# An RWKV-style layer with a quantised feed-forward part: the step reordered, seven loop bodies written out

## Chip, cores, metric

One core of a Trainium2 chip runs the whole kernel. The metric is device time in microseconds, the median of the runs; less is better.

## What is computed

The input `x` (4, 1024, 256) is layer-normalised, and two branches read the result: a linear attention with a state that decays (RWKV-6), and a feed-forward part whose operands are rounded to a 4-bit grid in blocks of 16. The output is their sum with `x`:

```python
xn = _layernorm(x, axis=-1)
x = x + _L0_attn_ref(xn, ...) + _L0_ffn_ref(xn, ...)

# attention, per head:
y = ri @ (S + uh[:, None] * kv)      # uh: the bonus
S = di[:, None] * S + kv
# afterwards: group norm of y, times silu(g), times Wo

# feed-forward: fp4_linear quantises both operands
gate = fp4_linear(x, w_gate); y = fp4_linear(x, w_up)
h = jax.nn.silu(gate) * y
return fp4_linear(h, w_down)
```

## The kernel before

Time is cut into 8 chunks of 128 rows (`CHUNKS`), all four batches at once; one chunk is a step. Each engine has its instruction stream written out by hand, and semaphores order the streams. A step has two parts: `front(step)` makes the projections of this chunk and finishes the last one (group norm, output projection, half of its feed-forward part), and `levels(step)` makes the attention inside the chunk by seven doubling levels, with the other half of the feed-forward part between the levels. After the last step `finish` does what is left. Step 0 also quantises the weights. TensorE's stream is written out for all steps; VectorE, ScalarE, GpSimd and SyncE run steps 2 to 6 in a loop (`Fori`).

Names that matter here:

- A level `n` on TensorE (`level`, L380, matmuls L413; the last one L396 and L403) multiplies rescaled queries and keys into `pair[1 - n % 2]`. VectorE's `rescale` (L1042) prepares queries and keys together for the next level, `keep_level` copies a level's result out.
- Feed-forward unit `u` (two for each of four batches): `gate_up` (L348), twelve matmuls into the one buffer `gu`; `silu` on ScalarE; `ffn_product` (L993) on VectorE reads `gu`, and only then may the next `gate_up` start. After two units `ffn_scale`, `ffn_round` (VectorE) and `scale_hidden` (GpSimd) quantise the row; `hidden_transposes` (L362) turns it on TensorE, `hidden` copies it out, `down` (L373) multiplies it, `add_down` (L1023) adds the result and frees `ft` for the transposes of the next row.
- The bonus (L598) is a matmul of ones into `pair[0]`; `bon` (L1197) copies it out, and level 1 waits for that copy.
- `recurrence` (L447): for each of 8 blocks the state's part (L459), then four small matmuls (L463). For the lower 64 positions it takes `near` with all 128 rows times `vlow`, whose lower half is `v` and whose upper half is zero; for the upper 64 it takes `far`, 128 rows, times `vv`. Its result goes to `y_bonus`, `y_stats` and the group norm.
- `head_stats` (L949) and `head_xn` make the layer norm of the next chunk, inside `levels`.

Of the kernel before, what the change touches and what calls it, by code (L numbers as in the profile page):

```python
# [41 lines left out]
KEPT = 3  # L42
KT = -(-I // P)
# [72 lines left out]
def build(nc, x, vecs, w_lora, b_lora, td_a, td_b, w_proj, w_gu, w_dn, ident, masks, head_ones, out):  # L116
    with ExitStack() as ctx:
# [22 lines left out]
        xl = sb("xl", [P, B, C])  # L140
# [26 lines left out]
        vlow = sb("vlow", [P, HBS, 2, HS])  # L167
# [11 lines left out]
        fo = sb("fo", [P, B, C])  # L179
# [22 lines left out]
        s_xl, s_store = sem("s_xl"), sem("s_store")  # L202
# [4 lines left out]
        s_gu, s_trh, s_dn, s_wt = sem("s_gu"), sem("s_trh"), sem("s_dn"), sem("s_wt")  # L207

        s_res, s_xnt, s_lh, s_xqt, s_tdh, s_dec = sem("s_res"), sem("s_xnt"), sem("s_lh"), sem("s_xqt"), sem("s_tdh"), sem("s_dec")
# [49 lines left out]
        def _(sp):  # L259
            def load(step):  # L260

                if later(step):
                    sp.wait_ge(s_res, before(step))
                    sp.wait_ge(s_xn, before(step))
                sp.dma_start(xl[:], x_v[step]).then_inc(s_xl, 16)
# [30 lines left out]
            store(0)  # L296
            with sp.Fori(2, CHUNKS - 1) as step:
                load(step + 1)
                store(step - 1)
            store(CHUNKS - 2)  # L300
            store(CHUNKS - 1)
# [4 lines left out]
        def _(pe):  # L306
# [41 lines left out]
            def gate_up(step, u):  # L348
                b, hh = u // 2, u % 2
                if u == 0:  # L350
# [3 lines left out]
                terms = [(k, xs, ws) for k in range(HALVES) for xs, ws in ((xqt_hi, wgu_hi), (xqt_hi, wgu_lo), (xqt_lo, wgu_hi))]  # L354
                for part in range(2):
                    c0 = part * I + hh * HI
                    for n, (k, xs, ws) in enumerate(terms):
                        mm = pe.matmul(gu[:, part * 512:part * 512 + HI], xs[:, k, b * L:(b + 1) * L], ws[:, k, c0:c0 + HI],  # L358
                                       start=(n == 0), stop=(n == len(terms) - 1))
                mm.then_inc(s_gu, 1)  # L360
# [19 lines left out]
            def level(step, n):  # L380
# [9 lines left out]
                if n == 1:  # L390
                    pe.wait_ge(s_bon, through(step))
# [55 lines left out]
            def recurrence(step, more=True):  # L447

                pe.wait_ge(s_keep, through(step, KEPT))
                pe.wait_ge(s_up, through(step, 7))  # L450
                if later(step):
                    pe.wait_ge(s_state, before(step))
                for hb in range(HBS):
                    if hb == HBS // 2 and more:
                        head_transposes(step + 1)
                    h, b = hb // B, hb % B
                    to, n = pair[0][:, hb * P:(hb + 1) * P], b * HALVES + h
                    for t in (slice(0, HS), slice(HS, L)):
                        pe.matmul(to[t], rr[:, hb, t], state[:, hb, :], start=True, stop=False)  # L459
                    for q in range(2):  # L460
                        for t in (slice(0, HS), slice(HS, L)):
                            keys, values = (far, vv) if t.start else (near, vlow)
                            mm = pe.matmul(to[t, q * HS:(q + 1) * HS], keys[:, q * HBS + hb, :], values[:, n, q], start=False, stop=(q == 1))  # L463
                mm.then_inc(s_ymm, 1)

            def front(step, tail=True):

                prev = step - 1
                if tail:
                    recurrence(prev)  # L470
# [24 lines left out]
                if tail:  # L495
                    down(prev, 1)
# [10 lines left out]
                if tail:  # L507
                    gate_up(prev, 5)
# [15 lines left out]
                if tail:  # L524
                    hidden_transposes(prev, 2)
# [28 lines left out]
                if tail:  # L554
                    pe.wait_ge(s_mix, before(step, 5) + 4)
                    output_projection(prev)
                    gate_up(prev, 7)
                pe.wait_ge(s_v, through(step))
                mix(G_MIX, pair[0])
                if not tail:  # L560
# [12 lines left out]
            def finish(step):  # L573

                recurrence(step, more=False)
                down(step, 0)
                gate_up(step, 4)
# [12 lines left out]
            def levels(step, more=True, tail=True):  # L590
# [14 lines left out]
                gate_up(step, 1)  # L605
                level(step, 3)
                gate_up(step, 2)
                level(step, 4)
                gate_up(step, 3)
                level(step, 5)  # L610
                if tail:
                    down(step - 1, 3)
                level(step, 6)
                if not tail:
# [3 lines left out]
                hidden_transposes(step, 0)  # L618
# [16 lines left out]
        def _(act):  # L635
# [16 lines left out]
            def head_xn(step):  # L652
                act.wait_ge(s_lnr, through(step))
                if later(step):
                    act.wait_ge(s_txn, before(step))
                    act.wait_ge(s_xqn, before(step))
                for b in range(B):
                    ins = act.activation(xn[:, b, :], xl[:, b, :], ACT.Identity, bias=lns[:, 2, b:b + 1], scale=lns[:, 3, b:b + 1])
# [29 lines left out]

            def weight_copy(g):
# [13 lines left out]
            def silu(step, u):  # L703
                act.wait_ge(s_gu, before(step, 8) + u + 1)
# [44 lines left out]
            def front(step, tail=True):  # L749
                prev = step - 1  # L750
                if tail:

                    act.wait_ge(s_ymm, through(prev))
# [31 lines left out]
                if tail:  # L785
                    hidden(prev, 2)
# [5 lines left out]
                for h in range(HALVES):  # L792
                    act.activation(ee[:, h, :].rearrange("p (t n) -> p t n", t=2), pair[1][:].rearrange("p (t h n) -> p h t n", t=2, h=HALVES)[:, h], ACT.Exp,
                                   bias=vec[:, TD_MIU + h:TD_MIU + h + 1]).then_inc(act_own, act_did.one())
                act.wait_ge(act_own, act_did.total())
# [5 lines left out]
                if tail:  # L801
                    affine(prev)
                    head_abs(step)
                    silu(prev, 6)
                act.wait_ge(s_vmm, through(step))
# [4 lines left out]
                act.copy(vlow[0:HS], pair[0][0:HS].rearrange("p (n q j) -> p n q j", q=2, j=HS)).then_inc(act_own, act_did.one())  # L810
# [5 lines left out]

                act.wait_ge(s_xl, through(step, 16))
                if later(step):
                    act.wait_ge(s_att, before(step))
                act.copy(fo[:], xl[:]).then_inc(s_res, 1)  # L820
# [14 lines left out]
            def finish(step):  # L835
                silu(step, 4)
# [10 lines left out]
            def levels(step, more=True, tail=True):  # L847
                silu(step, 0)
                silu(step, 1)
                hidden_abs(step, 0)  # L850
                silu(step, 2)
                keep_block(step, 4)
                silu(step, 3)
                keep_block(step, 5)
                keep_far(step)
                if not tail:
                    weight_copy(GU_GROUPS)
                    weight_copy(GU_GROUPS + 1)
                if more:
                    head_xn(step + 1)  # L860
                hidden_abs(step, 1)
                hidden(step, 0)
                if more:
                    head_xnt(step + 1)
# [10 lines left out]
            with act.Fori(2, CHUNKS - 1) as step:  # L875
# [10 lines left out]
        def _(v):  # L886
# [62 lines left out]
            def head_stats(step):  # L949
                v.wait_ge(s_xl, through(step, 16))  # L950
                for b in range(B):
                    v.bn_stats(lnst[:, b, :], xl[:, b, :]).then_inc(dve_own, dve_did.one())
# [40 lines left out]
            def ffn_product(step, u):  # L993

                v.wait_ge(s_sg, before(step, 8) + u + 1)
                if u >= 4 or later(step):
# [5 lines left out]
            def ffn_scale(step, b):  # L1002
# [6 lines left out]
                v.reciprocal(sc[:, 1, :], sc[:, 0, :]).then_inc(dve_own, dve_did.one())  # L1009
                v.wait_ge(dve_own, dve_did.total())  # L1010
                normalise(row_blocks(b), row_blocks(b), sc[:, 1, :], 6.0 * BELOW).then_inc(s_hnorm, 1)
# [11 lines left out]
            def add_down(step, b):  # L1023
                v.wait_ge(s_dn, before(step, 4) + b + 1)
                v.wait_ge(s_res, through(step))
                to = fo if b < B - 1 else ot
# [15 lines left out]
            def rescale(step, n):  # L1042
# [9 lines left out]
                v.tensor_tensor(odd_even, odd_even, bcast(over, m), ALU.mult).then_inc(s_up, 1)  # L1052

# [43 lines left out]
            def add_attention(step):  # L1097
# [5 lines left out]
                v.tensor_tensor(ot, pair[1][:].rearrange("p (b c) -> p b c", b=B), fo[:], ALU.add).then_inc(s_att, 1)  # L1103

            def front(step, tail=True):
                prev = step - 1
                if not tail:
                    shift_mix(step)
                if not tail:
                    weight_piece(0)  # L1110
                    weight_piece(1)
                if tail:
                    y_bonus(prev)
                    shift_mix(step)
                    add_down(prev, 0)
                    y_stats(prev)
                    ffn_product(prev, 4)

                    v.wait_ge(s_kv, through(prev))
                    v.wait_ge(s_sdec, through(prev))  # L1120
                    for q in range(2):
# [286 lines left out]
```

## Time and profile before

| | us |
|---|---|
| median of three runs | 770.0 (760.86 to 773.11) |
| the profiled execution, time | 768.44 |
| the same execution, span of the trace | 766.6 |
| TensorE busy in the span | 645.3 (84%) |
| VectorE busy | 572.0 (75%) |
| ScalarE busy | 299.9 (39%) |
| GpSimd busy | 270.5 (35%) |

Shares are of the span. Busy time of TensorE counts a matmul until its modelled end, so matmuls overlap in it; a gap in its row is real idle time. In a view in order of time, the bracket at a row's end tells how long the engine stood idle before it and which instruction ended that. PEld is the loading of weights into TensorE. The granted clock is 1.00 at TensorE's higher level (2.4 GHz) and 0.50 at its lower one (1.2 GHz). The form `128*64` before the operands is the part of the array that an instruction takes: rows by columns.

### The profile page before, as it was taken

The page shows a single profiled execution, that of the slowest core. Times are in us where ns is not written, and L with a number is a line of the kernel's source. Part 1 is how long each engine was busy: PE and PEld are TensorE (multiplying, and loading weights), DVE is VectorE, ACT ScalarE, POOL GpSimd, SP SyncE. Part 2 cuts the span into 40 slices and gives each one's busy share as a digit, 9 for nine tenths or more (in the row PEclk, how much of TensorE's full clock was granted, in tenths as well). Part 3 has the DMA queues.
Part 4 walks back from the last instruction along what each step waited for, and adds up shares of the span by engine and source line. Part 5 has one row for each costly group of instructions (what it writes and reads, how often), then busy time and mean ns, then how long its engine had stood idle before and what let it go on. Part 6 is the DMA issues. An engine that isn't in the chain of part 4 may idle for free.

```text
span 766.6 us, 16990 instructions
## 1 busy us (share of the span) xinstructions
PE 645.3 (84%) x7002; PEld 473.5 (62%) x7002; DVE 572.0 (75%) x925; ACT 299.9 (39%) x492; POOL 270.5 (35%) x166
## 2 busy tenths in 40 slices
PE   0386769898998989898998989898898989899876
PEld 0143657467856667567756677467766577567754
DVE  1799775787878786887767787787767787778743
ACT  1134045442625335433525236342625335342411
POOL 2466214531363314531362314531353313631140
PEclk9978679999999999999999999999999999999998
DMA  6100000000000000000000000000000000000000
GB/s 197 59 0 28 2 2 1 1 27 3 29 1 0 29 28 3 1 28 3 29 0 1 29 2 29 1 27 3 29 0 1 28 3 29 1 1 3 29 1 27
DMA packets 14080, 13.74 MB, mean 18 GB/s; under 512 B 2048, under 2 KB 13760, under 8 KB 14016
## 3 DMA queue, kind: packets, MB, share of 16 engines
q1 hardware_dynamic: 14016, 12.76, 5.2%
q8 instruction: 55, 0.90, 0.5%
q14 instruction: 9, 0.07, 0.0%
HBM read 8.56 MB, written 4.19 MB: 17 GB/s over the span
## 4 chain that ended last, share of the span: by engine, by line
PE 46%; DVE 24%; issue 14%; POOL 6%; ACT 6%; SPq 2%; DMA 1%; DVEq 0%; ACTq 0%; POOLq 0%
PE ft L377 11%; PE gu L358 10%; DVE xx L986 5%; PE pair L413 4%; POOL xx L1272 3%; PE pair L344 3%; PE pair L492 3%; PE ft L370 3%; DVE hsc L1007 2%; PE pair L459 2%; PE pair L463 2%; DVE hv L1000 2%; DVE dt L1036 2%; POOL xv L1253 2%; PE pair L333 1%
## 5 line engine op out<-in xcount | busy, mean ns | idle before, releaser
L358 PE MATMUL gu<-wgu_hi,xqt_hi 128*128 128x352 f32 x256 | 91.3, 357 | 21.7 <-DVE hv L1000 20.5
L1278 POOL TENSOR_TENSOR raw<-hv,hsc 128x704 f32<-128x704 f32 x32 | 44.4, 1387 | 181.5 <-DVE hv L904 181.5
L377 PE MATMUL ft<-wdn,raw 128*128 128x256 f32 (+1 forms) x384 | 98.7, 400 | 4.5 <-ACT raw L732 4.4
L1272 POOL TENSOR_TENSOR xx<-xx,xnt 128x1024 f32<-128x1024 f32 x32 | 70.2, 2194 | 87.1 <-DVE xx L986 87.1
L344 PE MATMUL pair<-xx,wproj 128*128 128x512 f32 x192 | 91.2, 620 | 4.5 <-POOL xx L1272 4.5
L986 DVE SCALAR_TENSOR_TENSOR xx<-pair,vec,dxt 128x512 f32<-128x512 f32 x80 | 55.5, 744 | 52.3 <-PE pair L333 52.3
L377 PEld LDWEIGHTS ft<-wdn,raw 128*128 128x128 f32 (+1 forms) x384 | 70.0, 194 | 27.3 <-issue 14.3
L358 PE MATMUL gu<-wgu_lo,xqt_hi 128*128 128x352 f32 x256 | 84.0, 328 | 0.0
L358 PE MATMUL gu<-wgu_hi,xqt_lo 128*128 128x352 f32 x256 | 84.0, 328 | 0.0
L711 ACT ACTIVATE sg<-gu 128x352 f32<-128x352 f32 x64 | 29.6, 462 | 138.1 <-PE gu L358 138.0
L1052 DVE TENSOR_TENSOR rk_all<-rk_all,dt 128x1024 f32<-128x1024 f32 x56 | 73.1, 1305 | 10.5 <-PE pair L403 6.9
L413 PE MATMUL pair<-rk_all 64*64 64x32 f32 x3072 | 56.1, 223 | 20.2 <-DVE bon L1197 11.5
L344 PEld LDWEIGHTS pair<-xx,wproj 128*128 128x128 f32 x192 | 35.9, 197 | 59.4 <-issue 59.4
L358 PEld LDWEIGHTS gu<-wgu_hi,xqt_hi 128*128 128x128 f32 x256 | 49.4, 193 | 33.5 <-DVE hv L1000 25.0
L413 PEld LDWEIGHTS pair<-rk_all 64*64 64x64 f32 x3072 | 51.0, 138 | 29.7 <-issue 17.8
L358 PEld LDWEIGHTS gu<-wgu_lo,xqt_hi 128*128 128x128 f32 x256 | 49.5, 193 | 0.2
L1000 DVE TENSOR_TENSOR hv<-gu,sg 128x352 f32<-128x352 f32 x64 | 33.4, 522 | 21.4 <-ACT sg L711 21.4
L358 PEld LDWEIGHTS gu<-wgu_hi,xqt_lo 128*128 128x128 f32 x256 | 49.4, 193 | 0.0
L719 ACT ACTIVATE hmg<-hv 128x704 bf16<-128x704 f32 x32 | 25.3, 791 | 54.2 <-DVE hv L898 54.2
L731 ACT COPY raw<-ft 128x640 f32<-128x640 f32 x32 | 22.1, 692 | 60.0 <-PE ft L370 59.8
L1260 POOL TENSOR_TENSOR dxt<-xnt 128x1024 f32<-128x1024 f32 x8 | 15.2, 1894 | 73.6 <-ACT xnt L644 73.6
L370 PE MATMUL ft<-consts,raw 128*128 128x128 f32 x192 | 28.5, 286 | 14.9 <-POOL raw L1278 13.6
(147 smaller groups left out, 1335.8 us busy)
## 6 DMA issues: line engine op xcount, KB each, us to landing
xl<-in_x SPq DMA_DIRECT2D x8, 512.0 KB, 3.7
out<-raw SPq DMA_DIRECT2D x8, 512.0 KB, 2.8
raw<-in_w_gu SPq DMA_DIRECT2D x1, 1408.0 KB, 9.8
wproj<-in_w_proj SPq DMA_DIRECT2D x1, 1280.0 KB, 6.8
raw<-in_w_dn SPq DMA_DIRECT2D x1, 704.0 KB, 10.1
wblora<-in_b_lora SPq DMA_DIRECT2D x10, 32.0 KB, 1.7
walora<-in_w_lora SPq DMA_DIRECT2D x1, 160.0 KB, 2.9
wtdb<-in_td_b SPq DMA_DIRECT2D x2, 64.0 KB, 2.2
```

Source lines behind the costliest of these rows:

```text
L344: mm = pe.matmul(to[:, h * N:(h + 1) * N], wproj[:, w, k, h * P:(h + 1) * P], xx[:, f, k, :], start=(k == 0), stop=(k == HALVES - 1))
L358: mm = pe.matmul(gu[:, part * 512:part * 512 + HI], xs[:, k, b * L:(b + 1) * L], ws[:, k, c0:c0 + HI], start=(n == 0), stop=(n == len(term ...
L370: tr = pe.transpose(ft[0:w, t * P:(t + 1) * P], hx[:, b % 2, t * P:t * P + w], ident_sb)
L377: mm = pe.matmul(dn, hxt[0:w, t, :], wdn[0:w, t, :], start=(t == 0), stop=(t == KT - 1))
L413: mm = pe.matmul(to[half, c0:c0 + HS // 2].rearrange("p (n m) -> p n m", m=m), kk[rows, hb, half], odd, start=True, stop=True)
L711: act.activation(sg[:, u % 2, :], gu[:, 0:HI], ACT.Silu).then_inc(s_sg, 1)
L719: act.activation(blocked(hmg[:]), row_blocks(b), ACT.Abs, scale=HALF_STEP).then_inc(s_habs, 1)
L986: ins = v.scalar_tensor_tensor(xx[:, f, h, :], src[:, h * N:(h + 1) * N], lam, dxt[:, h, :], ALU.add, ALU.mult)
L1000: v.tensor_tensor(hidden_blocks(u), blocked(gu[:, 512:512 + HI]), blocked(sg[:, u % 2, :]), ALU.mult).then_inc(s_hm, 1)
L1052: v.tensor_tensor(odd_even, odd_even, bcast(over, m), ALU.mult).then_inc(s_up, 1)
L1272: pool.tensor_tensor(x3, x3, xnt0, ALU.add).then_inc(s_xx, 1)
L1278: pool.tensor_tensor(blocked(hx[:, b % 2, :]), row_blocks(b), bcast(hsc[:, b % 2, 0, :], BLOCK), ALU.mult).then_inc(s_hx, 1)
```

## The change

TensorE's stream is put in another order. In `levels`: the bonus goes to `ft`, so that level 1 needs no copy of it; `gate_up` of units 1 to 3 stand one level later; the third is split around level 6; row 3's `down` stands after level 2. The transposes of row 0 stand after the recurrence. In `front`, `gate_up` 4 and 5 stand before `down` 0 and 1, row 2's transposes and `gate_up` 6 after the transposes of `y`. The recurrence first does all parts of the state and then all small matmuls, and it takes `near` with 64 rows times `vv`: `vlow` and its copy are gone. `silu` waits for the gate half alone. The last rescaling is split: queries on VectorE (`last_queries`), keys on ScalarE (`last_keys`). On VectorE, `add_down` 0 moves behind `y_stats` and a product, the lower part of the input (`input_low`) behind the first rescaling. `head_stats`, `head_rstd` and `head_xn` move from `levels` into the front before. Three input buffers replace one and the copy `fo`: the residual is summed in the input buffer itself. The loops of four engines are written out. The core of the diff:

```diff
 def load(step):
-                if later(step):
-                    sp.wait_ge(s_res, before(step))
-                    sp.wait_ge(s_xn, before(step))
-                sp.dma_start(xl[:], x_v[step]).then_inc(s_xl, 16)
+                if step >= XBUFS:
+                    sp.wait_ge(s_att, through(step - XBUFS))
+                    sp.wait_ge(s_xn, through(step - XBUFS))
+                sp.dma_start(xl[:, step % XBUFS], x_v[step]).then_inc(s_xl[step % XBUFS], 16)
...
 def recurrence(step, more=True):
-                pe.wait_ge(s_keep, through(step, KEPT))
                 pe.wait_ge(s_up, through(step, 7))
+                pe.wait_ge(s_keep, before(step, KEPT) + 2)
...
                 for hb in range(HBS):
-                    if hb == HBS // 2 and more:
-                        head_transposes(step + 1)
+                    for t in (slice(0, HS), slice(HS, L)):
+                        pe.matmul(pair[0][t, hb * P:(hb + 1) * P], rr[:, hb, t], state[:, hb, :], start=(hb % 4 == 0), stop=False)
+                pe.wait_ge(s_keep, through(step, KEPT))
+                if more:
+                    head_transposes(step + 1)
+                for hb in range(HBS):
...
-                    for t in (slice(0, HS), slice(HS, L)):
-                        pe.matmul(to[t], rr[:, hb, t], state[:, hb, :], start=True, stop=False)
                     for q in range(2):
-                        for t in (slice(0, HS), slice(HS, L)):
-                            keys, values = (far, vv) if t.start else (near, vlow)
-                            mm = pe.matmul(to[t, q * HS:(q + 1) * HS], keys[:, q * HBS + hb, :], values[:, n, q], start=False, stop=(q == 1))
+                        u = q * HBS + hb
+                        pe.matmul(to[0:HS, q * HS:(q + 1) * HS], near[0:HS, u, :], vv[0:HS, n, q], start=False, stop=(hb % 4 == 3 and q == 1))
+                        mm = pe.matmul(to[HS:L, q * HS:(q + 1) * HS], far[:, u, :], vv[:, n, q], start=False, stop=(hb % 4 == 3 and q == 1))
...
 def front(step, tail=True):        # TensorE
                     recurrence(prev)
-                    down(prev, 0)
+                    hidden_transposes(prev, 0)
                     pe.wait_ge(s_xnt, through(step))
+                    pe.wait_ge(s_k6, through(prev))
...
                     gate_up(prev, 4)
+                    down(prev, 0)
...
-                    down(prev, 1)
+                    gate_up(prev, 5)
...
-                    gate_up(prev, 5)
+                    down(prev, 1)
...
-                    hidden_transposes(prev, 2)
...
                     y_transposes(prev)
+                    hidden_transposes(prev, 2)
+                    gate_up(prev, 6)
                     down(prev, 2)
-                    gate_up(prev, 6)
...
 def levels(step, more=True, tail=True):        # TensorE
                 level(step, 0)
-                pe.wait_ge(s_g, through(step))
...
-                        mm = pe.matmul(pair[0][t, hb * P:hb * P + HS], rk[:, hb, t], consts[:, c0:c0 + HS], start=True, stop=True)
+                        mm = pe.matmul(ft[t, hb * HS:(hb + 1) * HS], rk[:, hb, t], consts[:, c0:c0 + HS], start=True, stop=True)
                 mm.then_inc(s_bonmm, 1)
                 level(step, 1)
+                pe.wait_ge(s_bon, through(step))
                 if tail:
                     hidden_transposes(step - 1, 3)
                 gate_up(step, 0)
                 level(step, 2)
+                if tail:
+                    down(step - 1, 3)
+                level(step, 3)
                 gate_up(step, 1)
-                level(step, 3)
+                level(step, 4)
                 gate_up(step, 2)
-                level(step, 4)
-                gate_up(step, 3)
                 level(step, 5)
-                if tail:
-                    down(step - 1, 3)
+                gate(step, 3)
                 level(step, 6)
+                up(3)
...
-                hidden_transposes(step, 0)
...
+            def last_keys(step):        # ScalarE, after keep_far
+                act.wait_ge(s_lev, through(step, 7))
+                for hb in range(HBS):
+                    at = DT_AT[HS] + 2 * hb + 1
+                    ins = act.mul(kk[:, hb, 0:HS], kk[:, hb, 0:HS], dt[:, at:at + 1])
...
+            def last_queries(step):        # VectorE
+                v.wait_ge(s_lev, through(step, 7))
+                v.wait_ge(s_up, before(step, 7) + 6)
+                over = dt[:, DT_AT[HS]:DT_AT[HS] + 2 * HBS].rearrange("p (n two) -> p n two", two=2)[:, :, 0]
+                v.tensor_tensor(rr[:, :, HS:L], rr[:, :, HS:L], bcast(over, HS), ALU.mult).then_inc(s_up, 1)
...
+            def front(step):        # VectorE
+                prev = step - 1
+                y_bonus(prev)
+                shift_mix(step)
+                y_stats(prev)
+                ffn_product(prev, 4)
+                add_down(prev, 0)
+                add_state(prev)
+                if step + 1 < CHUNKS:
+                    head_stats(step + 1)
+                ffn_product(prev, 5)
+                stream(step, W_MIX, 0, pair[0])
...
 def levels(...):        # VectorE
                 rescale(step, 0)
+                bonus(step)
+                input_low(step)
+                rescale(step, 1)
                 keep_level(step, 0)
...
+                rescale(step, 4)
+                row_scales(step, 0)
                 ffn_product(step, 2)
-                rescale(step, 4)
+                rescale(step, 5)
+                row_normalise(step, 0)
+                ffn_product(step, 3)
+                last_queries(step)
                 ffn_round(step, 0)
-                if more:
-                    head_stats(step + 1)
-                ffn_product(step, 3)
-                rescale(step, 5)
-                if tail:
-                    add_down(step - 1, 3)
-                rescale(step, 6)
                 ffn_scale(step, 1)
                 ffn_round(step, 1)
```

## Rows read from the trace of the kernel before

**Rows 1.** Stretches: length; busy PE, PEld, DVE, ACT, POOL (instructions); granted clock; DMA.
```profile
178.25:264.22 85.97, 78.48 (x877) 58.14 (x877) 67.15 (x111) 37.41 (x62) 30.94 (x19) 0.98 0.04 14
264.22:349.67 85.45, 77.17 (x876) 56.63 (x877) 67.15 (x111) 37.41 (x62) 31.00 (x19) 1.00 0.04 14
349.67:438.27 88.60, 80.30 (x877) 59.33 (x877) 67.25 (x111) 37.52 (x62) 31.02 (x19) 0.96 0.04 13
```
**Rows 2.** TensorE in order of time, one step: start, duration, instruction, idle before.
```profile
264.22 1.13 PE L413 MATMUL pair<-rk_all 64*64 64x32 f32 x64 [1.60 <-DVE bon L1197]
...
277.86 0.43 PE L358 MATMUL gu<-wgu_hi,xqt_hi 128*128 128x352 f32 x1 [2.01 <-DVE hv L1000]
...
284.80 0.40 PE L396 MATMUL pair<-rk_all 64*128 64x64 f32 x2 [0.71 <-issue]
...
299.21 0.88 PE L370 MATMUL ft<-consts,raw 128*128 128x128 f32 x6
...
318.50 0.87 PE L370 MATMUL ft<-consts,raw 128*128 128x128 f32 x6 [1.96 <-POOL raw L1278]
```
**Rows 3.** VectorE in order of time, around the recurrence of the same step.
```profile
292.41 1.22 DVE L1080 TENSOR_TENSOR yy<-pair,raw 128x1024 f32<-128x1024 f32 x1 [0.39 <-PE pair L463]
294.27 2.51 DVE L973 SCALAR_TENSOR_TENSOR xmt<-dxt,vec,xnt 128x512 f32<-128x512 f32 x2 [0.64 <-POOL dxt L1260]
296.71 0.41 DVE L1029 TENSOR_TENSOR fo<-ft,fo 128x256 f32<-128x256 f32 x1
...
300.28 0.53 DVE L1000 TENSOR_TENSOR hv<-gu,sg 128x352 f32<-128x352 f32 x1
...
307.43 2.73 DVE L986 SCALAR_TENSOR_TENSOR xx<-pair,vec,dxt 128x512 f32<-128x512 f32 x4 [5.32 <-PE pair L333]
```
**Rows 4.** TensorE and PEld in order of time, where the form changes.
```profile
282.87 0.59 PE L377 MATMUL ft<-wdn,raw 128*128 128x256 f32 x2
283.40 0.48 PE L377 MATMUL ft<-wdn,raw 64*128 64x256 f32 x1
...
283.40 0.18 PEld L377 LDWEIGHTS ft<-wdn,raw 64*128 64x128 f32 x1 [0.33 <-issue]
...
346.75 0.24 PE L413 MATMUL pair<-rk_all 64*64 64x32 f32 x4
346.92 0.28 PE L598 MATMUL pair<-consts,ee 128*64 128x64 f32 x2
...
289.01 0.22 PE L463 MATMUL pair<-vv,far 128*64 128x64 f32 x1
289.22 0.33 PE L313 MATMUL pair<-consts,xn 128*128 128x128 f32 x1
```
**Rows 5.** TensorE's groups in the step 264.22 to 349.67, forms apart: busy, mean ns.
```profile
L370 PE MATMUL ft<-consts,raw 128*64 128x128 f32 x4 | 1.1, 272 | 0.0
```
**Rows 6.** TensorE in order of time, first block of the recurrence in this step.
```profile
287.45 0.22 PE L463 MATMUL pair<-vlow,near 128*64 128x64 f32 x1
...
287.68 0.42 PE L459 MATMUL pair<-state,rk_all 128*64 128x128 f32 x4
```
**Rows 7.** The next step's recurrence: a stretch with its granted clock, then TensorE.
```profile
372.70:375.70 3.00, 3.00 (x43) 3.00 (x45) 2.07 (x4) 2.78 (x6) 0.00 (x0) 0.52 0.13 42
...
372.67 0.58 PE L459 MATMUL pair<-state,rk_all 128*64 128x128 f32 x4 [0.58 <-ACT far L684]
...
373.40 0.71 PE L459 MATMUL pair<-state,rk_all 128*64 128x128 f32 x4
```
**Rows 8.** VectorE's statistics as a stretch; then TensorE in step 0.
```profile
280.58:283.05 2.47, 2.33 (x13) 1.00 0.00 0
...
81.39 1.93 PE L413 MATMUL pair<-rk_all 64*64 64x32 f32 x64 [8.75 <-DVE ee L1170]
...
100.26 0.43 PE L358 MATMUL gu<-wgu_hi,xqt_hi 128*128 128x352 f32 x1 [2.01 <-DVE hv L1000]
...
107.07 0.66 PE L396 MATMUL pair<-rk_all 64*128 64x64 f32 x2 [3.56 <-issue]
```

More of the change, by code:

```diff
@@ L42 @@
 KEPT = 3
+XBUFS = 3
 KT = -(-I // P)
@@ L295, in _ @@
             load(2)
[L296 to L301, printed above, removed]
+            for step in range(CHUNKS):
+                if step + XBUFS < CHUNKS:
+                    load(step + XBUFS)
+                store(step)
             sp.wait_ge(s_store, 16 * CHUNKS)
@@ L346, in project, with ffn_part, gate @@
                 return mm
-            def gate_up(step, u):
+            def ffn_part(u, part):
                 b, hh = u // 2, u % 2
+                terms = [(k, xs, ws) for k in range(HALVES) for xs, ws in ((xqt_hi, wgu_hi), (xqt_hi, wgu_lo), (xqt_lo, wgu_hi))]
+                c0 = part * I + hh * HI
+                for n, (k, xs, ws) in enumerate(terms):
+                    mm = pe.matmul(gu[:, part * 512:part * 512 + HI], xs[:, k, b * L:(b + 1) * L], ws[:, k, c0:c0 + HI],
+                                   start=(n == 0), stop=(n == len(terms) - 1))
+                return mm
+            def gate(step, u):
                 if u == 0:
@@ L353, in gate_up, with up @@
                     pe.wait_ge(s_hm, before(step, 8) + u)
[L354 to L360, printed above, removed]
+                ffn_part(u, 0).then_inc(s_gate, 1)
+            def up(u):
+                ffn_part(u, 1).then_inc(s_gu, 1)
+            def gate_up(step, u):
+                gate(step, u)
+                up(u)
             def hidden_transposes(step, b):
@@ L815, in front @@
                     silu(prev, 7)
[L817 to L820, printed above, removed]
+                else:
+                    head_xn(step + 1)
                 act.wait_ge(s_rmm, through(step))
@@ L849, in levels @@
                 silu(step, 1)
+                keep_block(step, 4)
+                silu(step, 2)
+                keep_block(step, 5)
+                silu(step, 3)
                 hidden_abs(step, 0)
[L851 to L854, printed above, removed]
                 keep_far(step)
+                last_keys(step)
                 if not tail:
@@ L874, in _ @@
             levels(1)
-            with act.Fori(2, CHUNKS - 1) as step:
+            for step in range(2, CHUNKS - 1):
                 act_did.next_step(step)
@@ L949, in head_stats @@
             def head_stats(step):
[L950 removed]
+                v.wait_ge(s_xl[step % XBUFS], through(step // XBUFS, 16))
+                if later(step):
+                    v.wait_ge(s_xn, before(step))
                 for b in range(B):
[L952 removed]
+                    v.bn_stats(lnst[:, b, :], xl[:, step % XBUFS, b, :]).then_inc(dve_own, dve_did.one())
                 v.wait_ge(dve_own, dve_did.total())
@@ new lines, in add_attention, with add_state @@
+                v.tensor_tensor(ot, pair[1][:].rearrange("p (b c) -> p b c", b=B), xl[:, step % XBUFS], ALU.add).then_inc(s_att, 1)
+            def add_state(step):
+                v.wait_ge(s_kv, through(step))
+                v.wait_ge(s_sdec, through(step))
+                for q in range(2):
+                    rows = slice(q * HS, q * HS + HS)
+                    kv = pair[1][rows, :].rearrange("p (n j) -> p n j", j=P)[:, :, q * HS:(q + 1) * HS]
+                    own = state[rows, :, q * HS:(q + 1) * HS]
+                    ins = v.tensor_tensor(own, kv, own, ALU.add)
+                    if q == 0:
+                        ins.then_inc(dve_own, dve_did.one())
+                ins.then_inc(s_state, 1)
@@ L1166, in front, with products @@
+            def products(step):
                 v.wait_ge(s_r, through(step))
@@ L1231, in _ @@
             levels(1)
-            with v.Fori(2, CHUNKS - 1) as step:
+            for step in range(2, CHUNKS - 1):
                 dve_did.next_step(step)
@@ L1358, in _ @@
             levels(1)
-            with pool.Fori(2, CHUNKS - 1) as step:
+            for step in range(2, CHUNKS - 1):
                 pool_did.next_step(step)
```

252 lines of the change are left out of this document (120 added, 132 removed).

## The prediction

> **What bounds the kernel now.** I read the stretches of one step first [rows 1]. An undisturbed step takes 85.45 us; TensorE is busy for 77.17 of it, VectorE for 67.15, ScalarE for 37.41, GpSimd for 31.00. So TensorE sets the step, with 8.28 us of waits, and VectorE is next with little room: whatever waits for VectorE waits for its queue. Then I read TensorE in order of time [rows 2]: 1.60 us before level 1 (for the bonus copy), 2.01 before unit 3's gate half (for the product that frees `gu`), 0.71 before level 6, 1.96 before the transposes of row 2 (for GpSimd); 0.58 before the recurrence stands in [rows 7]. That is 6.86 us; the other 1.4 are waits of under 0.6 each. Third, the clock [rows 1, 7]: some steps take 88.60 us because the clock falls to 1.2 GHz twice for a few microseconds, once right after the waits of 0.7 and 0.58 us. So one fall costs about (88.60 - 85.45) / 2 = 1.6 us. In the six full steps there are five: two in each of two steps, one in the step of 85.97 us.
>
> The profiled execution took 768.44 us with a span of 766.6, so 1.84 us lie around it. It stands 1.6 us below the median of 770.0. I sum against the span.
>
> **The reordering, per step.** I follow TensorE's new list from level 0, each wait at the place where its last signal now comes.
> - Level 1 waits only for the first rescaling, no longer behind the low part of the input and the copy: 1.60 becomes about 0.35.
> - Unit 3's gate half has a level and another unit between it and the product that it needs, and `silu` starts half a unit earlier: 2.01 becomes 0.1.
> - Before level 6, 0.3 is left of 0.71: the statistics (2.47 us [rows 8]) have left VectorE's queue. They go where VectorE waits 5.32 us for TensorE's mixes [rows 3], so they cost nothing there; without that gap they would cost 2.5.
> - The recurrence now waits for `last_queries`, queued on VectorE behind the product of unit 3, whose `up` half stands directly before the recurrence. 0.53 for the product [rows 3], about 0.7 for the queries (an estimate: half the elements of the 1.22 us addition in [rows 3]) and 0.2 for hand-overs: 0.58 becomes 1.4.
> - Row 2's transposes stand later, but GpSimd now adds `x` for V ahead of that row's scaling: 1.96 becomes about 1.55. Of the small waits I keep 0.6.
>
> Sum: 8.28 becomes 0.35 + 0.1 + 0.3 + 1.4 + 1.55 + 0.6 = 4.3.
>
> One wait is new. `add_down` 0 frees `ft` for row 1's transposes. Today it ends at 297.1 [rows 3] and TensorE comes at 299.21 [rows 2], 2.1 us of margin. Now it stands behind `y_stats` and a product, which take until 300.28 + 0.53, so 3.7 us later, and behind it wait the state's addition and the statistics. TensorE comes some 3 us earlier; VectorE's own chain (the second row's scaling and rounding, `y_bonus`, `shift_mix` [rows 3]) comes about 2 us earlier. That gives a wait of 1.6 to 2.8 us; I take 2.0. So 6.3 us of 8.28 remain: the reordering gains 2.0 us per step.
>
> **Edits costed at nothing.** ScalarE loses two copies and gets `last_keys`; it is free for 48 us of each step [rows 1], and the transposes of the keys that wait for it come after the whole recurrence. GpSimd's bonus product waits for the fourth rescaling; behind it stands only row 0's scaling, which needs a later rounding. The loads go through the same SyncE queue, none behind a wait that the store behind it hasn't got too, and come a step or more ahead. The step outside the loops took 85.97 us with one fall [rows 1], so written-out loops neither cost nor gain.
>
> **The recurrence: a change of form, 32 times.** The lower half's matmuls took 128 rows by 64 columns, as the upper half's do. With `near[0:HS]` they take 64 rows: `64*64` and `128*64` now alternate over 8 x 2 x 2 = 32 matmuls. Today a block's four small matmuls, eight records, take 287.68 - 287.45 = 0.23 us, two columns side by side, so a record takes 0.23 / 4 = 0.058 [rows 6]. What a change of form does stands in [rows 4]: inside one `down`, with nothing to wait for, the 64-row matmul starts 0.06 us before the end of the 128-row one (282.87 + 0.59 = 283.46), and its weights are not loaded ahead: PEld stands idle for 0.33 us. From `64*64` to `128*64` it is 346.92 - 346.75 = 0.17 us; from `128*64` to `128*128` 0.21. So the array empties at each change. Against that: the transposes of 64 columns among those of 128 take 272 ns each [rows 5], and six of a row together 0.88 us [rows 2], without a visible gap; so a change of columns alone may be free.
>
> The rows show no alternation in different columns. From below it costs nothing; at 0.17 it is 32 x (0.058 + 0.17) - 8 x 0.23 = 5.5 us; at 0.21 it is 6.7; with 0.06 more for a first matmul that is itself longer, 8.7. I take 5.5, from the same pair of forms. Two of these us go where TensorE would wait for `add_down` 0 anyway, since that chain waits for the recurrence only from `y_bonus` on. Cost per recurrence 3.5, for eight 28 us.
>
> The Trainium skill (TensorEngine Tiling (Array Packing), Key Properties) says that changing the tiling mode, not just the tile, drains TensorE. The 64-row matmul inside `down` agrees; the transposes of 64 columns do not show it. The same section lets different tiles load and multiply in parallel, which would be the first rival.
>
> **The clock.** The new stretch of about 7 us has one matmul in the array at a time, with gaps. The clock fell today after 1.3 us of waits among small matmuls [rows 2, 7], so I expect it to fall in most recurrences: eight falls there instead of two, one fewer elsewhere (unit 3's wait is gone). That nets five to six at 1.6, so 9 us. Bounds: none, and two stretches per recurrence, 22 us. That it costs something at half clock shows in the state's matmuls: 0.71 against 0.42 us [rows 6, 7].
>
> **Start and finish.** In step 0 VectorE is never idle before the products for which TensorE waits 8.75 us, so the statistics cost 2.5 there; but the waits of 2.01 and 3.56 us behind go [rows 8], the second because the statistics stood in that queue: 2.5 - 1.95 - 3.55 = -3.0. In the finish row 1's transposes come no earlier, for the same `add_down` 0: 0.
>
> **Sum.** 766.6 - 6 x 2.0 - 3.0 + 28 + 9 = 788.6; with 1.84 around it 790.4, so 790 us.
>
> **Rivals.**
> 1. The two forms run side by side, as they lie in different columns; falls stay as they are. 766.6 - 15 + 1.84 = 753 us, faster. For it: [rows 5] and the two columns that overlap today [rows 6]. Against: [rows 4]. It decides where eight recurrences cost less than 15 us beyond their cover: at a start-to-start of under 0.12 us without falls.
> 2. The forms cost, but the clock does not follow, since matmuls are always under way: 766.6 - 15 + 28 + 1.84 = 781 us; with 0.14 per change 773. For it: in the undisturbed step waits of 2.01 and 1.96 us brought no fall [rows 1, 2].
> 3. VectorE takes TensorE's place: row 1's transposes wait 4.5 instead of 2.0 us, the reordering loses 0.5 per step, and that wait covers more of the recurrence: 766.6 + 3 - 3 + 8 x 1.0 + 9 + 1.84 = 785 us. For it: 67.15 of 85.45 us busy, and a chain in which each link waits [rows 3]. Against: `shift_mix` took 2.51 us beside GpSimd's scaling there, and may get shorter.
>
> **How the numbers follow.** Under 2% counts as no change, about what a measurement of this kernel can tell (754.6 to 785.4). My forecast: 0.50, own range 776 to 810 (change of form 0.14 to 0.27, clock 0 to 22 us). Rival 1: 0.22, 743 to 758 (a reordering of up to 3 us per step). Rival 2: 0.20, 770 to 781. Rival 3: 0.08, 778 to 792. Faster by over 2%: most of rival 1, 0.20. Within 2%: rivals 2 and half of 3, the low end of my own and the high end of rival 1, 0.34. Slower: 0.46. The range 752 to 808 leaves out half of rival 1 and the top of mine, under 2 in 10.
>
> **What would show it.** The small matmuls of the recurrence start 0.2 us or more apart, not 0.03, and the second part of a recurrence lasts about 7 us instead of 1.9; the granted clock falls there in most steps. No wait over 0.5 before level 1 and unit 3's gate half; 1.4 before the state's matmuls. Row 1's transposes without a wait if the forms cost, about 2.0 us after `add_down` if they don't. I am wrong if the small matmuls overlap in pairs as now, or if the clock stays up through them.

## The result, and the profile after

| | before | after |
|---|---|---|
| median, us (4 runs each) | 771.56 | 800.5 (797.9 to 805.04) |
| ratio, 95% interval | 1 | 1.0464 (1.0329 to 1.06) |
| profiled execution, us (span) | 768.44 (766.6) | 799.46 (797.7) |
| mean granted clock over the span | 0.957 | 0.932 |

The changed kernel is slower by 4.6%, inside the forecast range and 10 us above the forecast of 790. One step as a stretch, from bonus to bonus, in the columns of [rows 1] (length; busy PE, PEld, DVE, ACT, POOL; granted clock; DMA share, GB/s):

```profile
272.93:361.55 88.62, 85.17 (x883) 63.10 (x876) 66.88 (x110) 37.25 (x69) 31.60 (x19) 0.96 0.04 13
```

TensorE waits less than before (88.62 - 85.17 = 3.45 us against 8.28) and still the step is longer than the undisturbed 85.45: the time is in TensorE's own busy time. All waits of over 0.2 us of that step, as in [rows 2]:

```profile
274.42 1.14 PE L419 MATMUL pair<-rk_all 64*64 64x32 f32 x64 [0.34 <-DVE rk_all L1080]
...
291.18 0.40 PE L402 MATMUL pair<-rk_all 64*128 64x64 f32 x2 [0.23 <-ACT near L684]
...
294.63 1.97 PE L461 MATMUL pair<-state,rk_all 128*64 128x128 f32 x32 [1.27 <-DVE rk_all L1087]
...
328.88 3.67 PE L341 MATMUL pair<-xx,wproj 128*128 128x512 f32 x8 [0.41 <-POOL xx L1315]
...
335.90 0.87 PE L376 MATMUL ft<-consts,raw 128*128 128x128 f32 x6 [1.15 <-POOL raw L1321]
```

And its recurrence behind the state's matmuls (L461; L470 near, L471 far; L376 row 0's transposes, L483 the keys', L350 gate 4), as in [rows 6, 7], with the granted clock of two stretches of it:

```profile
297.55 0.33 PE L470 MATMUL pair<-vv,near 64*64 64x64 f32 x2
297.81 0.33 PE L471 MATMUL pair<-vv,far 128*64 128x64 f32 x2
298.07 0.32 PE L470 MATMUL pair<-vv,near 64*64 64x64 f32 x2
...
303.85 0.47 PE L470 MATMUL pair<-vv,near 64*64 64x64 f32 x2
304.26 0.47 PE L471 MATMUL pair<-vv,far 128*64 128x64 f32 x2
...
307.08 1.54 PE L376 MATMUL ft<-consts,raw 128*128 128x128 f32 x6
308.42 1.91 PE L483 MATMUL pair<-consts,rk_all 128*128 128x128 f32 x8
309.98 0.56 PE L350 MATMUL gu<-wgu_hi,xqt_hi 128*128 128x352 f32 x1
...
303.50:309.90 6.40, 6.40 (x32) 5.31 (x32) 2.71 (x5) 1.24 (x4) 0.51 (x1) 0.50 0.02 4
294.63:303.40 8.77, 8.77 (x86) 6.94 (x86) 6.69 (x7) 4.27 (x12) 4.05 (x3) 1.00 0.00 0
```

One small matmul stands in the trace as two records. It starts 0.257 us after the one before it, where [rows 6] had four small matmuls in 0.23. The 32 last from 297.55 to 307.08, 9.5 us. From 303.5 on the granted clock is 0.50 (1.2 GHz): the distance grows to 0.403, and the transposes of row 0 and of the keys take 1.54 and 1.91 us, where the kernel before had 0.88 [rows 2] and 1.09.

### The profile page after: what moved, and what is told of

Its sections match the earlier page's. It is cut to its first block and busy times, and to the rows that moved or that the text cites. A ratio compares the mean times of both kernels' runs of the same rounds, so it can differ in the third digit from the quotient of the medians.

```text
span 797.7 us, 16469 instructions
## 1 busy us (share of the span) xinstructions
PE 708.9 (89%) x7002; PEld 521.7 (65%) x7002; DVE 567.6 (71%) x925; ACT 299.1 (37%) x540; POOL 274.0 (34%) x165
## 5 line engine op out<-in xcount | busy, mean ns | idle before, releaser
L1315 POOL TENSOR_TENSOR xx<-xx,xnt 128x1024 f32<-128x1024 f32 x32 | 80.6, 2519 | 87.1 <-DVE xx L1008 87.1
L350 PE MATMUL gu<-wgu_hi,xqt_hi 128*128 128x352 f32 x256 | 94.3, 368 | 4.2 <-DVE hv L1023 4.2
L341 PE MATMUL pair<-xx,wproj 128*128 128x512 f32 x192 | 89.4, 616 | 3.5 <-POOL xx L1315 3.5
L350 PE MATMUL gu<-wgu_lo,xqt_hi 128*128 128x352 f32 x256 | 84.2, 329 | 0.0
L350 PE MATMUL gu<-wgu_hi,xqt_lo 128*128 128x352 f32 x256 | 83.8, 327 | 0.0
L1080 DVE TENSOR_TENSOR rk_all<-rk_all,dt 128x1024 f32<-128x1024 f32 x48 | 58.9, 1226 | 25.3 <-PE pair L419 25.0
L350 PEld LDWEIGHTS gu<-wgu_hi,xqt_hi 128*128 128x128 f32 x256 | 50.0, 195 | 13.8 <-issue 7.5
L350 PEld LDWEIGHTS gu<-wgu_lo,xqt_hi 128*128 128x128 f32 x256 | 49.9, 195 | 1.7 <-issue 1.7
L350 PEld LDWEIGHTS gu<-wgu_hi,xqt_lo 128*128 128x128 f32 x256 | 49.6, 194 | 0.0
L922 DVE SCALAR_TENSOR_TENSOR hv<-hmg,hv 128x704 f32<-128x704 bf16 x32 | 36.0, 1126 | 18.0 <-ACT hmg L741 18.0
L471 PE MATMUL pair<-vv,far 128*64 128x64 f32 x256 | 48.7, 280 | 0.0
L1335 POOL TENSOR_TENSOR gns<-gns,expo 128x16 f32<-128x16 f32 x8 | 23.3, 2910 | 73.2 <-DVE gns L959 73.2
```

The lines of the kernel that those rows point to most:

```text
L341: mm = pe.matmul(to[:, h * N:(h + 1) * N], wproj[:, w, k, h * P:(h + 1) * P], xx[:, f, k, :], start=(k == 0), stop=(k == HALVES - 1))
L471: mm = pe.matmul(to[HS:L, q * HS:(q + 1) * HS], far[:, u, :], vv[:, n, q], start=False, stop=(hb % 4 == 3 and q == 1))
L922: v.scalar_tensor_tensor(blocks, binade, FLAT, blocks, ALU.max, ALU.add).then_inc(dve_own, dve_did.one())
L1315: pool.tensor_tensor(x3, x3, xnt0, ALU.add).then_inc(s_xx, 1)
```

## The experiments

**The form undone.** The old form of the near matmuls is put back, all else stays changed:

```
-  pe.matmul(to[0:HS, ...], near[0:HS, u, :], vv[0:HS, n, q], ...)
+  pe.matmul(to[0:HS, ...], near[:, u, :], vlow[:, n, q], ...)   # vlow: rows 64-127 zero, copied by ScalarE
```

> The changed kernel with one part undone: the 32 small matmuls for queries 0-63 of a recurrence run over all 128 rows again (against a copy of the values whose upper rows are zero), so all 64 of its TensorE instructions have the form 128*64. Theory (changing the tile form drains the array): the second part of a recurrence falls from 9.6 us to about 2, what that uncovers is the 2.0 us wait of row 1's transposes for add_down 0, and the clock stays up in most steps: 8 x 7.6 - 7 x 2.0 = 47 us less, 5 to 10 more by the clock, 743 to 755. Rival (the form costs nothing and the new order is what lost the time): the second part stays above 8 us, 795 to 803.

Measured: 743.26 us, ratio to before 0.965 (0.9606 to 0.9694), at the low end of the theory's range. TensorE, the start of the second part (the small matmuls), and row 1's transposes:

```profile
282.80 0.22 PE L471 MATMUL pair<-vlow,near 128*64 128x64 f32 x1
282.81 0.22 PE L472 MATMUL pair<-vv,far 128*64 128x64 f32 x1
282.86 0.22 PE L471 MATMUL pair<-vlow,near 128*64 128x64 f32 x1
282.87 0.22 PE L472 MATMUL pair<-vv,far 128*64 128x64 f32 x1
...
294.40 0.84 PE L377 MATMUL ft<-consts,raw 128*128 128x128 f32 x6 [2.21 <-DVE xl L1059]
```

The records lie in pairs again, one in each half of the columns, a pair every 0.058 us; the part begins at 282.64 and lasts 1.9 us. The wait for `add_down` 0 that the forms covered is there, 2.21 us. The step is 81.82 us. So this part alone, with the clock that follows it, costs 57 us, and everything else in the change together gains 27.

**The form alone,** in the kernel before and in its old order:

```
   keys, values = (far, vv) if t.start else (near, vlow)
+  ks = slice(0, L) if t.start else slice(0, HS)
-  mm = pe.matmul(to[t, ...], keys[:, ...], values[:, n, q], ...)
+  mm = pe.matmul(to[t, ...], keys[ks, ...], values[ks, n, q], ...)
```

> The kernel before with this part alone: its matmuls of the near keys run over rows 0-63 only, in the old order (state's two, then near and far in turn for each head). Theory (the form): 32 changes per recurrence at 0.2 us each, 6.4 us x 8 = 51 us more, and a lower clock in every recurrence, 815 to 835. Rival (no cost of the form): 766 to 775, and the matmuls lie 0.06 us apart as before.

Measured: 827.51 us, 1.0714 (1.0641 to 1.0786), inside the theory's range. The loss needs nothing else of the change. From bonus to bonus two of the six steps take 91.7 us, three 95.5 and one 93.05, against 85.45 undisturbed. A step with and one without falls of the clock, and the recurrence of the first, in the columns of [rows 1]:

```profile
283.61:379.11 95.50, 87.92 (x883) 64.04 (x876) 66.16 (x110) 37.50 (x63) 31.00 (x18) 0.95 0.04 12
570.07:661.83 91.76, 83.47 (x882) 59.99 (x877) 66.07 (x110) 37.51 (x63) 31.00 (x18) 1.00 0.04 13
311.88:322.81 10.93, 10.93 (x102) 7.81 (x100) 3.48 (x5) 4.45 (x9) 3.23 (x2) 1.00 0.05 17
```

At full clock the form costs 6.3 us a step, 32 x 0.2; the small matmuls start 0.257 us apart here too. A step of 95.5 has three falls of the clock, which cost 3.8 us together. That part of the theory did not come true as written: the recurrences of all six steps run at full clock, and the three falls of the step shown begin at 288.0, 301.7 and 349.5, outside its recurrence. Why the clock falls there is not shown.

**The same forms, sorted.** First the sixteen 64-row matmuls of all heads, then the sixteen of 128 rows; and, between this and the changed kernel, two and two within each head:

```
   for hb in range(HBS):
       for q in range(2):
           near ...
+  for hb in range(HBS):        # e3_grouped; g_by_head closes only the loop over q here
+      for q in range(2):
           far ...
```

> The changed kernel with the recurrence's small matmuls in two runs, first the 16 over rows 0-63 of all heads, then the 16 over all rows: the same forms, with one change between them instead of 31. Theory (the change of form costs, not the form): the second part falls from 9.6 us to 2 to 3, 745 to 760. Rival (the 64-row form is slow in itself, at 0.25 us each): the first run alone lasts 4 us and the second 1, 775 to 785. Rival (neither): 800.

> The changed kernel with the two small matmuls of 64 rows of a head first, then its two over all rows: 15 changes of form per recurrence where the changed kernel has 31 and e3 has 1. In e3 a small matmul takes 0.126 us, in the changed kernel 0.257 at full clock. Theory (a change costs 0.13 us, and lost overlap the rest): the second part lasts 4.0 + 15 x 0.13 = 6.0 us at full clock, 2.0 longer than in e3 and all of it on the path, 8 x 2.0 = 16 us more than e3, 752 to 762 with some falls of the clock. Rival (a change in the middle of a run of several is hidden by loading ahead): as e3, 737 to 743.

Measured: 739.49 us, 0.9595 (0.9556 to 0.9633), below the theory's range, and 753.86 us, 0.9796 (0.9766 to 0.9825), inside it. TensorE, sorted:

```profile
281.04 2.08 PE L470 MATMUL pair<-vv,near 64*64 64x64 f32 x32
283.05 2.08 PE L476 MATMUL pair<-vv,far 128*64 128x64 f32 x32
...
292.81 0.84 PE L376 MATMUL ft<-consts,raw 128*128 128x128 f32 x6 [0.22 <-DVE xl L1062]
```

and by head, with the granted clock of the whole part:

```profile
285.76 0.44 PE L470 MATMUL pair<-vv,near 64*64 64x64 f32 x4
286.13 0.45 PE L473 MATMUL pair<-vv,far 128*64 128x64 f32 x4
286.51 0.44 PE L470 MATMUL pair<-vv,near 64*64 64x64 f32 x4
...
285.76:291.73 5.97, 5.97 (x65) 4.89 (x64) 3.84 (x4) 1.91 (x3) 3.01 (x3) 1.00 0.00 0
```

The 64-row form is no slower than the other: 2.0 us for sixteen of either, 0.126 each. What costs is the change. By head, two matmuls and a change take 0.373 us, so a change costs 0.373 - 2 x 0.126 = 0.12; in the changed kernel, one matmul and a change take 0.257, so a change costs 0.257 - 0.126 = 0.13. Sorted, the part lasts 4.0 us, because neighbours no longer lie in different halves of the columns; the pairs in [rows 6], and those above with the old form, take half of that. So an alternation loses twice: 0.07 us per matmul of overlap, and 0.13 for the change itself. By the Trainium skill (TensorEngine Tiling (Array Packing), Key Properties) a change of the tiling mode drains the engine, while different tiles can run in parallel. The trace agrees with both: 0.13 us for a change, and 0.058 us for a pair of records in the two halves. Whether the 0.13 us are a drain of the array or weights that are not loaded ahead, these runs do not separate.

Sorted, the recurrence takes 2.1 us more than with the old form, yet its step of 81.81 us is the same: row 1's transposes wait 0.22 us there instead of 2.21, until the same `add_down`.

**The clock.** Gate and up of unit 4 between heads 0-3 and 4-7 of the alternating matmuls:

```
   for hb in range(HBS):
+      if hb == HBS // 2 and more:
+          gate_up(step, 4)
       ...
-  gate_up(prev, 4)      # from behind the transposes of k
```

> The changed kernel with gate and up of unit 4, twelve matmuls of 352 columns, moved from behind the transposes of k to between heads 0-3 and 4-7 of the recurrence's small matmuls. The changes of form stay at 32, so the small matmuls take 2 x 4.8 us. Theory that the clock falls for the long stretch of small matmuls: it stays at full level in most steps, the k transposes and gate and up 4 run at full speed, 2.5 to 3.5 us less per step, less 0.8 that down 0 then waits for the copies of the transposed row 0: 780 to 790. Rival (the clock falls anyway, or what it takes is not on the path): 798 to 806.

Measured: 798.25 us (794.4 to 809.03), 1.04 (1.0317 to 1.0483): the rival's figure. TensorE, with the granted clock of a stretch, and two whole steps:

```profile
298.42 0.37 PE L472 MATMUL pair<-vv,near 64*64 64x64 f32 x2
298.72 0.47 PE L473 MATMUL pair<-vv,far 128*64 128x64 f32 x2
299.12 0.66 PE L350 MATMUL gu<-wgu_hi,xqt_hi 128*128 128x352 f32 x1
...
302.29 0.32 PE L350 MATMUL gu<-wgu_hi,xqt_lo 128*128 128x352 f32 x1
...
311.70 1.15 PE L493 MATMUL pair<-vv,ktok 128*64 128x64 f32 x32 [0.19 <-ACT ktok L789]
313.38 0.85 PE L376 MATMUL ft<-consts,raw 128*128 128x128 f32 x6 [0.53 <-DVE xl L1058]
...
298.70:301.90 3.20, 3.20 (x12) 3.06 (x12) 1.10 (x2) 0.00 (x0) 1.39 (x1) 0.50 0.00 0
270.21:358.80 88.59, 84.36 (x883) 62.10 (x877) 68.89 (x110) 37.28 (x69) 31.63 (x19) 0.98 0.04 13
449.37:536.49 87.12, 82.88 (x883) 60.71 (x877) 68.89 (x110) 37.26 (x69) 31.62 (x19) 1.00 0.04 14
```

In five of the six steps the clock falls all the same, in one of them twice. In the step of 88.59 us it falls at the end of the first half, and for half as long (3.2 us in the stretch shown, against 6.4 in the changed kernel). But now it falls on dense work: gate and up 4 take 3.42 us instead of 2.16. Small matmuls and the two sets of transposes are 2.2 us shorter, gate and up 1.3 longer, `down` 0 and what follows it 0.9 longer, with 0.7 of waits: the step of 88.59 us is that of the changed kernel. One step, the last row, has no fall, and takes 87.12 us: so the fall on this dense work costs 1.47 us. What the changed kernel's own step would gain without its longer fall no run measures.

**VectorE in the place of the forms.** With the old form, `add_down` 0 ahead of the end of y's statistics; then also `last_queries` ahead of product 3; then both moves in the sorted kernel:

```
-  y_stats(prev)
-  ffn_product(prev, 4)
-  add_down(prev, 0)
+  y_stats(prev, lambda: add_down(prev, 0))   # called behind the bn_stats
+  ffn_product(prev, 4)
...
-  ffn_product(step, 3)
   last_queries(step)
+  ffn_product(step, 3)          # f3, f4
```

> As e1_old_form (all small matmuls of a recurrence at 128 rows), and on VectorE add_down 0 stands directly behind the sixteen statistics of y, ahead of the seven small operations that finish them and of product 4. Theory: with the forms gone VectorE sets the step between the rounding of row 0 and add_down 0; e1 and e3 have the same step of 81.8 us though their recurrences differ by 2 us, and row 1's transposes wait 2.1 to 2.6 us for add_down 0 in e1. Seven operations of 0.17 and a product of 0.53 less ahead of it: 1.5 us less per step, 80.3 us, 731 to 736 in all. Rival (down 0 itself, or the state's addition that now comes later, takes the wait over): 740 to 745.

> As f1_add_down_first, and last_queries stands ahead of product 3 on VectorE, so that the state's matmuls wait for level 6 and one operation. Theory: the wait of 1.27 us before the state's matmuls falls to about 0.3; VectorE was idle there for 1.57 us before product 3, so its chain gets 0.7 shorter as well: 0.7 to 1.0 us less per step than f1, 726 to 731. Rival (the 1.27 us only move to the wait for add_down 0, which stays VectorE's): as f1, 731 to 736.

> As e3_grouped (first the 16 small matmuls over 64 rows, then the 16 over all rows), with add_down 0 and last_queries moved as in f3_both_first. Theory (VectorE set the step of e3 by 0.2 us only; its recurrence is 2.1 us longer than that of e1): the step becomes 81.8 - 0.2 - 1.0 = 80.6 us, 731 to 735, some 5 to 8 us above f3. Rival (VectorE sets all of them): the same time as f3.

Measured: 739.67 us, 0.9617 (0.959 to 0.9644); 735.02 us, 0.9552 (0.952 to 0.9584); 735.48 us, 0.9565 (0.9537 to 0.9593). The steps are 81.56, 80.82 and 81.12 us. In f1 the wait for `add_down` 0 fell from 2.21 to 0.63 as worked out, and most of it came back at two other places:

```profile
292.37 0.84 PE L377 MATMUL ft<-consts,raw 128*128 128x128 f32 x6 [0.63 <-DVE xl L1059]
...
303.09 0.65 PE L526 MATMUL pair<-xx,wtda 128*64 128x256 f32 x4 [0.47 <-POOL xx L1311]
...
304.32 0.65 PE L526 MATMUL pair<-xx,wtda 128*64 128x256 f32 x4 [0.57 <-POOL xx L1313]
```

f1 came out 0.3 us below its rival's range, but the time came back later than at the places that the rival names. f3 lies in its rival's range, but both its ranges were counted from a faster f1; from f1's measured step it gains 0.74 us, as the theory had it: the 1.27 us before the state's matmuls are gone, and 0.60 of them came back before row 1's transposes (0.63 to 1.23). For f4 the rival was right: with 2 us more of recurrence than f3 its step is only 0.30 us longer. Why VectorE and GpSimd are late ahead of the low-rank decay (L526) shows in f3, VectorE and GpSimd in order of time:

```profile
293.89 1.40 DVE L976 BATCH_NORM_STATS2 lnst<-xl 128x6 f32<-128x256 f32 x4
295.32 1.64 DVE L952 TENSOR_TENSOR lns<-lnst 128x4 f32<-128x4 f32 x1
...
297.15 1.80 DVE L956 TENSOR_SCALAR lns<-lns 128x4 f32<-128x4 f32 x1
...
295.04 1.91 POOL L1339 TENSOR_TENSOR yy<-yy,gns 128x1024 f32<-128x1024 f32 x1
297.02 1.90 POOL L1344 TENSOR_TENSOR yy<-yy,gns 128x1024 f32<-128x1024 f32 x1
```

The statistics of the next input stand on this path, and take 5.6 us (293.89 to 299.45, where product 5 starts) instead of the 2.47 of [rows 8]: two operations on 4 elements end with GpSimd's two passes over `yy` (296.96 and 296.95; 298.95 and 298.92). The same two in the kernel before, within the stretch of [rows 8]:

```profile
282.02 0.21 DVE L930 TENSOR_TENSOR lns<-lnst 128x4 f32<-128x4 f32 x1
...
282.41 0.17 DVE L934 TENSOR_SCALAR lns<-lns 128x4 f32<-128x4 f32 x1
```

**The statistics later,** in f3, behind the last stream and ahead of product 7; then ScalarE's magnitudes of row 1 ahead of its copy of the transposed input:

```
-  add_state(prev); head_stats(step + 1); ffn_product(prev, 5)
+  add_state(prev); ffn_product(prev, 5)
...
   stream(step, G_MIX, 4, pair[0])
+  head_stats(step + 1)
   ffn_product(prev, 7)
...
+  hidden_abs(step, 1)           # h2 only
   head_xnt(step + 1)
-  hidden_abs(step, 1)
```

> As f3_both_first, and the statistics of the next step's input (with GpSimd's and ScalarE's parts of them) stand later: on VectorE behind the last stream, ahead of product 7, on ScalarE at the end of the front. Theory: in f3 the statistics take 5.5 us of VectorE between add_state and product 5, beside GpSimd's scaling of y, and the stream for W and GpSimd's addition behind it come late for it: TensorE waits 0.48 and 0.57 us before the low-rank decay, 0.42 before K, 1.15 before row 2's transposes. Without them there the step falls from 80.8 to 78.2 us, 715 to 724 in all. Rival (they cost nothing where they stand, as the changed kernel's order means it): 733 to 738.

> As h1_stats_later, and ScalarE takes the magnitudes of row 1 ahead of the copy of the next input's transposes, for which VectorE was idle 0.96 us in f3. Theory: the wait of 1.23 us of row 1's transposes for add_down 0 falls by 0.9, 0.9 us per step less than h1: 708 to 717. Rival (the copy, 0.5 to 1 us later, delays the shift and the mix behind it, and the wait stays): as h1.

Measured: 729.1 us, 0.9448 (0.9414 to 0.9483), and 732.62 us, 0.9505 (0.947 to 0.9539). The first is the fastest kernel of the study, between the theory's range and the rival's. Its step is 80.06 us, not 78.2: the two waits before the decay are gone, those before K and row 2 stayed (0.42, 1.15), and one grew:

```profile
256.86 1.14 PE L420 MATMUL pair<-rk_all 64*64 64x32 f32 x64 [0.89 <-DVE rk_all L1082]
```

The first rescaling, for which level 1 waits, now runs into GpSimd's scaling of row 3 and takes 1.78 us instead of 1.23. The second is slower than the first, which neither the theory nor the rival had: the wait of row 1's transposes falls by 0.66 us, but the transposes of the keys now wait 0.85 us for the copy.

## Why the prediction was right, and where its sizes were off

Going by starts of the bonus matmuls, the span divides into a start, step 0, six steps and the rest:

| | before | old form (e1) | after |
|---|---|---|---|
| to the bonus of step 1 | 175.53 | 176.21 | 184.35 |
| six steps | 519.45 | 492.20 | 532.08 |
| from the bonus of step 7 | 71.62 | 71.79 | 81.27 |
| span | 766.6 | 740.2 | 797.7 |

- **The change of form.** Right in kind, and taken from the right pair of forms: 0.13 us for a change where I had 0.17 (the distance from the first of the four records of [rows 4]; from the last it is 0.15). But I had put a matmul without one at 0.058, its time when paired, and it is 0.126 when it stands alone. So the distance is 0.257, not 0.228, and the second part would last 8.2 us at full clock: 6.3 lost per recurrence instead of 5.5.
- **The cover.** Right in steps: 2.0 us of it were to fall where TensorE waits for `add_down` 0; the wait is 2.21 with the old form and none after. In the finish it is there too: the same wait is 2.58 us with the old form and 0.61 after. Still the finish takes 81.27 us instead of 71.79, 9.5 where I had 3.5 and a share of the clock. The granted clock is 0.50 there from 743.9 to 754.0: the 32 small matmuls last 10.95 us, and row 0's transposes and gate and up 4 take 1.3 us more than with the old form.
- **The clock.** It fell in every recurrence, as forecast. Its price was too low, for the falls are longer: I took 1.6 us from the kernel before, where the clock was down for 3.0 us in the stretch of [rows 7]; here it is 6.4 us. Nine matmuls at 0.403 instead of 0.257 are 1.3 us, both sets of transposes 1.4, gate 0.2: 2.9 in sum. With the form and the cover that is 6.3 + 2.9 - 2.2 = 7.0 us a step, measured 88.62 - 81.82 = 6.8. Form and clock together were 28 + 9 = 37 us over the span; they are 797.7 - 740.2 = 57.5. That a fall has one price is itself too simple: the one in the step of 85.97 us [rows 1] cost 0.5 us.
- **The reordering, per step.** -2.0 forecast, 81.82 - 85.45 = -3.6 measured. The waits came out as listed (0.34 before level 1, none before unit 3's gate, 0.23 before level 6, 1.27 before the state, 1.15 before row 2), 2.6 us less in sum. The other 1.0 us are in TensorE's busy time, 77.17 to 76.14 in e1, spread over many groups; what they are stays open. And with the old form the clock falls once in six steps, where the kernel before had five falls. That makes -27 us where I had -12.
- **The start.** -3.0 forecast, +0.7 in e1. Level 0 starts 2.33 us later (83.72 instead of 81.39), near the 2.5 of the forecast, and the waits of 2.01 and 3.56 are gone. What I missed is a wait of 3.99 us before the last weight transposes, for ScalarE's copy of `wdn`, in place of 1.21: TensorE's gain was spent there.
- **The rivals.** The first, forms side by side (753), is out by the 0.257. The second, without falls (781), is out by the granted clock. The third, VectorE as the bound, is false for the changed kernel, where row 1's transposes do not wait, and true as soon as the forms are gone: e1 and e3 have one step with recurrences of different lengths.
- **An edit costed at nothing.** The statistics cost nothing behind a recurrence of 9.5 us: VectorE still stands idle for 2.04 us behind them (320.57 to 322.61). Without the forms they do cost: h1 gains 6 us by moving them. The condition stood in the text (the gap of 5.32 us on VectorE); in f3 VectorE comes to the same stream without a gap.

Over the span that is 31 us instead of 22: 20 more for the forms and their clock, 15 less by the reordering, 4 more at the start. So the forecast was near partly by luck: two terms were too small on opposite sides.

## What to carry to other kernels

Small matmuls of different tile forms belong in runs, not in turn: here 31 changes in each of eight recurrences cost 57 us, with the lower clock that came with them, and the same matmuls sorted cost nothing that another engine did not already set. Where a form is chosen to save rows, check what its neighbour was paired with: two matmuls in different column halves of one form took the time of one. And when a stall goes, read which engine set the end of it; a step that doesn't change with 2 us of work says that it is not TensorE.

## What the runs showed of the hardware

- A busy engine did not keep the clock. In the changed kernel TensorE is busy for all of the 8.77 us before the fall: the state's matmuls, the transposes, then one small matmul at a time. I had put the fall in the kernel before down to the waits ahead of it; here the last wait ahead is the 1.27 us before the state's matmuls, and the old form, sorted and by head have the same wait without a fall. Nor do alternating forms always lose the clock: by head, where the small matmuls last 5.97 us, it stays at 1.00, and with the form alone in the kernel before, where the state's matmuls stand between every four of them, it stays at 1.00 over 10.93 us. What decides it these runs do not separate.
- Two VectorE operations on 128x4 elements, 0.21 and 0.17 us in the kernel before, took 1.64 and 1.80 beside a GpSimd operation and ended with it. The Trainium skill (SBUF — State Buffer, SBUF: two separate sides) says that GpSimd's operations and certain VectorE ones share a port pair that one of them holds for a whole instruction; these two rows of f3 agree.
